# Bringing the queries to the other quadrants: six SBUF-to-SBUF DMAs in place of ten copies

**Trace summary.** How to read it: one execution, slowest core, us unless ns; L and a number is a source line. 1 busy time by engine, 2 the same in 40 slices (tenths; PEclk the granted TensorE clock), 3 DMA queues, 4 the chain that set the end, 5 groups by cost and what they waited for, 6 DMA issues and landing times.

```text
span 545.8 us, 14404 instructions
## 1 busy us (share of the span) xinstructions
PE 523.1 (96%) x6014; PEld 295.8 (54%) x6014; DVE 399.7 (73%) x658; ACT 118.7 (22%) x248; POOL 25.5 (5%) x75
## 2 busy tenths in 40 slices
PE   8975899999999999999999999999999999999996
PEld 7443526546464646556464646456464736465444
DVE  1149768878878788978878787978878787887622
ACT  0130411305050312304050412204050402213030
POOL 1000000000000000000000000000000000000000
PEclk7896989999999999999999999999999999999999
DMA  8915647291937557391928466491919375580000
GB/s 297 410 36 227 254 186 312 97 407 31 376 127 309 194 220 291 121 390 27 419 82 327 168 248 264 148 364 54 424 51 366 129 284 230 187 310 17 20 18 17
DMA packets 21683, 115.15 MB, mean 211 GB/s; under 512 B 3231, under 2 KB 3231, under 8 KB 9119
## 3 DMA queue, kind: packets, MB, share of 16 engines
q1 hardware_dynamic: 21660, 114.81, 54.4%
HBM read 111.13 MB, written 3.67 MB: 210 GB/s over the span
## 4 chain that ended last, share of the span: by engine, by line
PE 93%; ACT 2%; DVE 2%; DMA 1%; issue 1%; SPq 0%; POOLq 0%; POOL 0%; ACTq 0%
PE scores L637 32%; PE attended L621 31%; PE bank_c L598 11%; PE bank_a L647 3%; PE bank_a L648 3%; PE bank_a L651 3%; PE scores L678 3%; PE scores L608 2%; ACT xnT L308 2%; PE bank_a L583 2%; PE bank_b L608 1%; PE attended L666 1%; PE bank_c L670 1%; DMA bkc<-in_L_xattn_bk 1%; DVE signs_low L517 0%
## 5 line engine op out<-in xcount | busy, mean ns | idle before, releaser
L372 DVE STREAM_TRANSPOSE turned<-keys 128x768 f32<-128x768 f32 x256 | 235.4, 954 | 41.7 <-PE scores L637 38.2
L637 PE MATMUL scores<-turned,qT 32*56 32x384 f32 (+1 forms) x4096 | 177.8, 486 | 7.8 <-DVE turned L372 7.8
L621 PE MATMUL attended<-keys,probsT 125*56 125x512 f32 x768 | 169.9, 599 | 2.4 <-ACT probsT L308 2.4
L637 PEld LDWEIGHTS scores<-turned,qT 32*56 32x56 f32 x4096 | 94.5, 126 | 93.0 <-issue 43.1
L621 PEld LDWEIGHTS attended<-keys,probsT 125*56 125x56 f32 x768 | 51.4, 131 | 108.6 <-issue 104.4
L308 ACT ACTIVATE xnT<-bank_a 128x480 f32<-128x480 f32 x16 | 9.1, 570 | 321.5 <-PE bank_a L583 321.5
L598 PE MATMUL bank_c<-xnT,wqk 128*128 128x112 f32 x512 | 61.2, 278 | 4.9 <-ACT xnT L308 4.9
L598 PEld LDWEIGHTS bank_c<-xnT,wqk 128*128 128x128 f32 x512 | 58.4, 192 | 8.5 <-ACT xnT L308 7.5
L308 ACT ACTIVATE qT<-qT 32x448 f32<-32x448 f32 x64 | 36.8, 576 | 21.3 <-DVE qT L405 20.1
L423 DVE TENSOR_REDUCE gmax<-scores 120x4 f32<-120x1536 f32 x16 | 28.1, 1757 | 17.2 <-PE scores L637 17.2
L324 ACT ACTIVATE probs<-scores,ebias 120x512 f32<-120x512 f32 x48 | 32.4, 683 | 13.2 <-DVE ebias L430 13.2
(11 more groups left out here) (76 smaller groups left out, 303.9 us busy)
## 6 DMA issues: line engine op xcount, KB each, us to landing
keys<-in_ctx SPq DMA_DIRECT2D x95, 1024.0 KB, 8.0
x_norm<-in_x SPq DMA_DIRECT2D x32, 112.0 KB
x_res<-in_x SPq DMA_DIRECT2D x32, 112.0 KB
out<-result SPq DMA_DIRECT2D x32, 112.0 KB
keys<-in_L_xattn_Wk SPq DMA_DIRECT2D x1, 1024.0 KB, 4.9
keys<-in_L_xattn_Wq SPq DMA_DIRECT2D x1, 1024.0 KB, 7.2
keys<-in_L_ffn_sign SPq DMA_DIRECT2D x1, 1024.0 KB, 22.4
keys<-in_ctx SPq DMA_DIRECT2D x1, 896.0 KB
```

The source lines that it names most:

```text
L372: nc.vector.transpose(turned[:, j % SLOTS, :, :, :].rearrange("p b k c -> p (b k) c"), keys[par][:, :, :, QUAD * j:QUAD * (j + 1)].rearran ...
L621: mm = pe.matmul(attended[b * HALF:b * HALF + T, :], probsT[0:Q, k, b * HALF:b * HALF + T], keys[par][0:Q, b, k, :], start=(k == 0), stop= ...
L637: mm = pe.matmul(columns[b * HALF:b * HALF + T, :, 0:n], qT[rows, (j - i) % QUADS, j // QUADS, b, :], turned[rows, j % SLOTS, b, :, 0:n], ...
```

**Old kernel.**

| | before |
|---|---|
| median of 3 runs (lowest to highest) | 547.47 us (545.8 to 547.68) |
| the profiled execution: its own time, its span | 547.56 us, 545.8 us |
| TensorE busy (matmuls) | 523.1 us, 96% |
| VectorE busy | 399.7 us, 73% |
| ScalarE busy | 118.7 us, 22% |
| share of TensorE in the chain that ended last | 93% |
| ScalarE's moves of queries | 64, 576 ns each |
| VectorE's moves of queries | 64 of 385 ns and 32 of about 389 ns |
| DMA share from 277 to 284 us (middle of one step) | 0.00 |

**Task.**

```python
Q = layernorm(x) @ Wq + bq
K = ctx @ Wk + bk
attn = softmax(Q @ K.T / sqrt(512))
x = x + attn @ ctx
x = x + layernorm(x) @ sign * softplus(scale)
```

**Modification.** The ten copies of a step (four by ScalarE, six by VectorE) are gone. ScalarE issues six DMAs from SBUF to SBUF on its own queue instead, two for each slot, and TensorE waits for one semaphore on which all six count.

```diff
-            def q_spread(p):
+            def q_spreads(p):
                 act.wait_ge(q_copied, p + 1)
-                for i in range(QUADS):
-                    f = (i + 1) % QUADS
-                    copy(qT[QUAD * i:QUAD * (i + 1), 1, :, :, :],
-                         qT[QUAD * f:QUAD * (f + 1), 0, :, :, :]).then_inc(q_spread_act, 1)
+                for s in range(1, QUADS):
+                    n = QUAD * (QUADS - s)
+                    act.dma_start(qT[0:n, s, :, :, :], qT[QUAD * s:128, 0, :, :, :]).then_inc(q_spread, 16)
+                    act.dma_start(qT[n:128, s, :, :, :], qT[0:QUAD * s, 0, :, :, :]).then_inc(q_spread, 16)
...
-            q_spread(0)
+            q_spreads(0)
...
                 if not is_last(p):
-                    q_spread(p + 1)
+                    q_spreads(p + 1)
...
-            def q_spread(p):
-                dve.wait_ge(q_copied, p + 1)
-                for i in (0, 2):
-                    f = (i + 2) % QUADS
-                    nc.vector.tensor_copy(qT[QUAD * i:QUAD * (i + 2), 2, :, :, :],
-                                          qT[QUAD * f:QUAD * (f + 2), 0, :, :, :]).then_inc(q_spread_dve, 1)
-                for i in range(QUADS):
-                    f = (i + 3) % QUADS
-                    nc.vector.tensor_copy(qT[QUAD * i:QUAD * (i + 1), 3, :, :, :],
-                                          qT[QUAD * f:QUAD * (f + 1), 0, :, :, :]).then_inc(q_spread_dve, 1)
...
             q_add(0)
-            q_spread(0)
             x_normalise(1)
...
                     q_add(p + 1)
-                    q_spread(p + 1)
...
             def score(p):
-                pe.wait_ge(q_spread_act, p * QUADS + QUADS)
-                pe.wait_ge(q_spread_dve, p * 6 + 6)
+                pe.wait_ge(q_spread, p * 96 + 96)
```

More of the change, by code:

```diff
@@ L162, in xattn_ffn_kernel @@
         q_copied = sem("q_copied")
-        q_spread_act = sem("q_spread_act")
-        q_spread_dve = sem("q_spread_dve")
+        q_spread = sem("q_spread")
         gmax_ready = sem("gmax_ready")
```

**Predicted.** The prediction took TensorE, busy for 96% of the span, to set the end. It summed 547.5 + 4.9 (steps) - 1.8 (setup) = 550.6 and said 551.0 us for dearer ScalarE issues, range 545.2 to 560.

**Effect.** The edit cost 3.1% of the run time.

The changed kernel took 563.89 us (median of 4 runs, 562.47 to 565.56) against 547.55 us beside it: a ratio of 1.031, with a 95% interval of 1.027 to 1.034. It is 16.3 us slower. The profiled execution has a span of 563.6 us, against 545.8 us before; it is the slowest of the four (565.56 us), so the spans differ by 17.8 us and the medians by 16.3.

The account below looks back on a forecast made before the run.

Parts of the forecast that it names:

- That the copies taken off VectorE are worth nothing in a middle step: In a step VectorE loses 2.47 us of copies, but later idles 2.33 us until the scores free `turned`; worth nothing.
- That the transfers land in time: In a step, queries of p+1 are wanted about 11 us after their moves began; DMA engines are idle, so transfers should land.
- That the issues delay `probsT`, the first copy of the transposed numerators, and with it attend: In a step, six ScalarE issues at SyncE's 3.03 us delay the copy 0.45 us, attend 0.35 us; 4.9 us over 14 steps.
- 0.3 us of slack: Before attend in a step: about 0.3 us of slack in all around ScalarE's `probsT` copy.
- The prediction's allowance for dearer issues on ScalarE: An issue may cost more on ScalarE than on SyncE, so the forecast was raised from 550.6 to 551.0 us.
- That the setup wins 1.8 us: In the setup VectorE's copies ahead of the first transpose vanish: up to 2.4 us won, less if transfers land late; 1.8 taken.
- That without any delay by ScalarE only the gain of the setup is left, 545.2 us: Strongest opposing case: ScalarE issues six DMAs in under 2.5 us, TensorE never waits, only the setup gain remains: 545.2 us.
- the gain of up to 2.4 us that the prediction had seen: In the setup, VectorE's copies ahead of the first transpose (1.63 us and 0.83 us) vanish, winning up to 2.4 us.

**Why the prediction was wrong.**

The main cause of the slowdown is ScalarE's time for issuing. Six `dma_start` on its queue take 3.76 us in each step (0.62 us each, 0.03 between), they stand ahead of the first copy of the softmax numerators that attend needs, and TensorE idles about 1.2 us a step for that copy: 17.4 of the 17.8 us by which the profiled spans differ. It shows in the list of waits: TensorE waited 2.4 us in all for these copies before and 20.3 us after. It is confirmed by moving the same issues behind the copies, on the same queue, which gave 542.03 us instead of 563.89, and by having SyncE issue the same six, which gave 540.06 us.

**That the copies taken off VectorE are worth nothing in a middle step: held.** VectorE's work fell by 37 us, and its wait for the scores to free `turned` grew from 38.2 to 65.8 us. With SyncE issuing, where both VectorE and ScalarE are relieved and nothing is put on either, a middle step took 30.44 us against 30.46 before.

**That the transfers land in time: held in the steps.** They landed a median of 2.3 us after their issue, and the DMA engines had been idle at this point of the step. The prediction read the time they had too short: before, attend ended 13.8 us after the moves began (280.73 to 294.57 us), not about 11. The Trainium skill, page "DMA: Bandwidth & Descriptors", section "Anatomy of one DMA — SWDGE (gpsimd) path", gives a fixed part of about 2.0 us per DMA that GpSimd issues, mostly the wait for the write's receipt; these DMAs, from another engine's queue, agree with 2.0 to 2.5 us for 80 of the 96, the others 2.7 to 3.5. Two runs show where it does not hold. With the issues moved behind the copies, some met the loads of `keys` in step 0, and TensorE waited 2.66 us for them. With each DMA cut into two by partitions, the last of twelve in the setup landed 8.85 us after its issue, behind the first loads of `keys`, and of the 10 us by which the first scores started later than with six, 6 are this landing.

**That the issues delay `probsT`, the first copy of the transposed numerators, and with it attend: the right mechanism at the wrong size.** This is the step that failed: the length of six issues on ScalarE. The prediction took six issues to last 3.03 us, from a row of SyncE's six loads of `keys`, and got 0.45 us for the copy and 0.35 us for attend, 4.9 us over 14 steps. Measured were 3.76 us for the issues and 0.11 us more until the copy started: the copy came 1.30 us later, and a step became 1.24 us longer, 17.4 us over 14 steps. The error in the cost of six issues is only a quarter, but about 2.7 us had to be subtracted first (the 2.38 us of ScalarE's own copies and 0.3 us of slack), so an error of 0.84 us made of 0.35 us a step 1.24, three and a half times as much. These 14 waits are 12.5 us of the error. The prediction's allowance for dearer issues on ScalarE came to 0.4 us of the whole time. Its reason was wrong as well: SyncE needs nearly as long for these DMAs (0.59 us) as ScalarE (0.62 us). It is the DMAs within SBUF that were dearer than those from or to HBM (0.32 to 0.35 us), at each size tried here: with each cut into two by partitions, an issue still took 0.61 us, and the kernel 659.67 us.

The Trainium skill, page "DMA: Bandwidth & Descriptors", section "Issuing engines are not separate DMA queues", says that issuing from several engines "will only save the time on the sequencer it takes to initiate the DMA, which is usually small relative to the DMA itself". By this case's rows the ratio is as it says (0.62 us to 2.3 us until landing), and yet the small part set the end, because it lay on an engine on which TensorE waits, while the large one lay in slack.

**That the setup wins 1.8 us: about right for the setup, but step 0 was left out.** VectorE's first transpose began 2.50 us earlier. The first scores had to wait for the last transfer, which the prediction had named as what could shorten the gain; they started 0.73 us earlier and ended 1.94 us earlier. But in step 0 no feed-forward of an earlier step covers the moving of the queries. TensorE's idle time ahead of attend was 2.39 us there with the copies and became 3.80 us with the issues, so attend of step 0 started only 0.54 us earlier. It then ran at a granted clock of 0.50 (1.2 GHz) for longer and took 0.78 us more (12.99 us instead of 12.21), the scores and what follows them 0.22 us more, and the wait ahead of attend of step 1 is 1.18 us: by then the kernel was 1.64 us behind. With 16.1 us over 13 steps and 0.1 in the last, that is 17.8 us, the difference of the spans. Without the waits of steps 1 to 14, which the paragraph above counts, setup and step 0 cost some 0.5 us in place of winning 1.8.

**That without any delay by ScalarE only the gain of the setup is left, 545.2 us: too high.** (The prediction's own 1.8 us off 547.5 would give 545.7.) With the issues on SyncE the kernel ran in 540.06 us. The stages in the two traces place the gain:

| stage | before | issued by SyncE | gain |
|---|---|---|---|
| start of the first scores | 46.49 | 45.34 | 1.15 |
| from there to their end | 13.62 | 12.21 | 1.41 |
| from there to attend of step 0 | 8.83 | 6.43 | 2.40 |
| from there to attend of step 1 | 32.25 | 30.46 | 1.79 |
| all that follows, to attend of step 15 | 423.04 | 422.73 | 0.31 |

The sum is 7.1 us, all but 0.3 of it in the setup and the first step. The first two terms, 2.56 us, are VectorE's: its 16 transposes take 13.86 us in both kernels and began 2.55 us earlier, and the scores ended 0.87 us after the last of them in both. This is the gain of up to 2.4 us that the prediction had seen. These rows are the start of the transposes in the kernel before, then in the kernel with SyncE's issues, and there the wait of the first scores for the last transfer:

```profile
45.37 3.55 DVE L372 STREAM_TRANSPOSE turned<-keys 128x768 f32<-128x768 f32 x4
```

```profile
42.82 13.86 DVE L371 STREAM_TRANSPOSE turned<-keys 128x768 f32<-128x768 f32 x16
45.34 12.28 PE L622 MATMUL scores<-turned,qT 32*56 32x384 f32 x256 [6.55 <-DMA qT<-qT]
```

The other two, 4.2 us, are what the prediction did not see: in step 0 the kernel before already paid for its copies. TensorE waited 2.39 us for them, and from 69 to 73 us, in attend of step 0, the granted clock was 0.57. Without that wait it stayed at 1.00 (2.4 GHz), and attend took 10.44 us instead of 12.21. The wait in the kernel before, then the rows of the window view of the kernel before and of the kernel with SyncE's issues:

```profile
68.94 9.63 PE L621 MATMUL attended<-keys,probsT 125*56 125x512 f32 x36 [2.39 <-ACT probsT L308]
```

```profile
69.00:73.00 4.00, 4.00 (x12) 1.18 (x14) 3.97 (x7) 0.81 (x2) 0.66 (x2) 0.57 0.00 0
```

```profile
63.98:69.00 5.02, 5.02 (x25) 1.62 (x26) 4.99 (x8) 0.66 (x2) 0.74 (x2) 1.00 0.60 150
```

**What to carry to other kernels.**

A DMA is work for the engine that issues it: price each `dma_start` at its own length in the trace of a like transfer, and place it behind what another engine waits for, or on a queue whose engine has nothing else to do. Where a chain of small items stands against a slack of its own length, the range must be made from the uncertainty of the whole chain, because only the difference reaches the end. And read the first step apart: the work that covers a wait in the middle may be absent there, and an idle TensorE can pay a second time through its clock: 1.8 us in attend after a wait of 2.39 us here.

**What the runs showed of the hardware.**

- An issue of a DMA within SBUF held its engine for a median of 0.62 us on ScalarE and 0.59 us on SyncE, whether it moved 32, 64 or 96 partitions, and 0.61 us at half of these. Loads of `keys` and `x` and the store of the result had medians of 0.32 to 0.35 us on SyncE. What of such a DMA costs the second 0.3 us (both ends in SBUF, or the form of the rows) was not taken apart.
- TensorE's granted clock after a wait ahead of attend: in a middle step of the kernel with twelve DMAs it was 0.50 after 5.01 us without work, and attend took 12.5 to 12.7 us in each of the 15 steps with queries to move. In step 0 of the changed kernel it was 0.50 after 3.80 us (attend 12.99 us), and in step 0 of the kernel before 0.57 from 69 to 73 us, after 2.39 us (12.21 us). With waits of 1.2 us, in the middle steps of the changed kernel, attend kept its 10.51 us.
- Transfers within SBUF landed a median of 2.3 us after their issue while the DMA engines had little other work. Behind six loads of 1 MB they landed up to 8.85 us after it.
